# Context transposes of a pair loop as 64-row tiles in two phases

### What does this kernel compute?

```python
q = (query @ Wq + bq).reshape(B, Nq, H, D).transpose(0, 2, 1, 3)
k = (key_value @ Wk + bk).reshape(B, Nkv, H, D).transpose(0, 2, 1, 3)
v = (key_value @ Wv + bv).reshape(B, Nkv, H, D).transpose(0, 2, 1, 3)
attn = jnp.einsum('bhqd,bhkd->bhqk', q, k) * scale
attn = jnp.clip(attn, -CLAMP, CLAMP)
attn = jax.nn.softmax(attn, axis=-1)
x = jnp.einsum('bhqk,bhkd->bqhd', attn, v).reshape(B, Nq, Cq)
return x @ Wo + bo
```

### What was edited?

The six transposes of 128 x 128 become twelve of 64 rows, two at a time on the two halves of the array, in two phases of six. In the first phase each half writes one of banks 0 and 1, in the second the other. Each bank now holds three transposed tiles (384 columns) instead of four in one and two in the other. In the loop the first phase stands where the transposes stood; the second is issued behind `weigh` of the odd item. The readers on ScalarE and VectorE take the same 768 columns as two blocks.

```diff
-            psT = pb[:, 0:2, :].rearrange("p a n -> p (a n)")[:, 0:3 * KT * P]
+            psT = pb[:, 0:2, 0:3 * P]
-                        nc.scalar.activation(TR[k][:, 0, :], psT, ACT.Copy).then_inc(t_hi, 1)
+                        nc.scalar.activation(TR[k][:, 0, :].rearrange("p (a n) -> p a n", a=2), psT, ACT.Copy).then_inc(t_hi, 1)
-                        nc.vector.tensor_tensor(TR[k][:, 1, :], psT, TR[k][:, 0, :].bitcast(f32), ALU.subtract).then_inc(t_lo, 1)
+                        nc.vector.tensor_tensor(TR[k][:, 1, :].rearrange("p (a n) -> p a n", a=2), psT,
+                                                TR[k][:, 0, :].bitcast(f32).rearrange("p (a n) -> p a n", a=2), ALU.subtract).then_inc(t_lo, 1)
-                    def transpose_context(n, k, loads):
-                        pe.wait_ge(ctx_in[k], loads)
-                        reach(pe, k_lo, n * 2)
-                        for x in range(2):
-                            for t in range(KT):
-                                o = (x * KT + t) * P
-                                nc.tensor.transpose(psT[:, o:o + P], CXl[k][:, x, t, :], ident[:])
-                        for t in range(KT):
-                            o = HIGH + t * P
-                            last = nc.tensor.transpose(psT[:, o:o + P], CXh[k][:, t].rearrange("p x c -> p (x c)"), ident[:])
-                        last.then_inc(t_done, 1)
+                    def transpose_context(n, k, loads, phase):
+
+                        if phase == 0:
+                            pe.wait_ge(ctx_in[k], loads)
+                            reach(pe, k_lo, n * 2)
+                        else:
+                            pe.wait_ge(t_crossed, n + 1)
+                        apart(pe)
+                        tiles = [CXl[k][:, x, t, :] for x in range(2) for t in range(KT)]
+                        tiles += [CXh[k][:, t].rearrange("p x c -> p (x c)") for t in range(KT)]
+                        for m in range(3):
+                            for h in range(2):
+                                bank = h ^ phase
+                                o = psT[:, bank, m * P + 64 * h:m * P + 64 * h + 64]
+                                last = nc.tensor.transpose(o, tiles[3 * bank + m][ROWS[h]], ident[ROWS[h], ROWS[h]])
+                        last.then_inc(t_done if phase else t_crossed, 1)
...
                         scores(a + 1, 1, p, j, 0)
                         if before(p, NP - 2):
-                            transpose_context(p + 2, j, i * LOADS + 2 * LOADS)
+                            transpose_context(p + 2, j, i * LOADS + 2 * LOADS, 0)
                         if after(p, 0):
                             pe.wait_ge(pt_act, p * 3)
                             weigh(1, 1 - j, 1 if j else 3)
+                        if before(p, NP - 2):
+                            transpose_context(p + 2, j, i * LOADS + 2 * LOADS, 1)
                         if more:
                             values(p + 1, 1 - j, 0)
                         scores(a + 1, 1, p, j, 1)
```

More of the change, by code:

```diff
@@ L403, in perceiver_kernel @@
                      "pt_dve", "pv_done", "recip_done", "rst_ready", "pst_ready", "rt_done", "fin_step", "o_free",
-                     "w2_in", "w2_hi", "wo_in", "wo_hi", "pads", "k_crossed", "v_crossed", "pt_crossed")
+                     "w2_in", "w2_hi", "wo_in", "wo_hi", "pads", "k_crossed", "v_crossed", "pt_crossed", "t_crossed")
             (t_done, t_hi, t_lo, k_done, k_hi, k_lo, q_ready, key_ready, v_done, v_evac, s_done, clipped,
              neg_max_ready, exp_done, pl_copied, pt_done, pt_act, pt_dve, pv_done, recip_done, rst_ready, pst_ready,
-             rt_done, fin_step, o_free, w2_in, w2_hi, wo_in, wo_hi, pads, k_crossed, v_crossed, pt_crossed) = (sem(n, cross) for n in names)
+             rt_done, fin_step, o_free, w2_in, w2_hi, wo_in, wo_hi, pads, k_crossed, v_crossed, pt_crossed, t_crossed) = (sem(n, cross) for n in names)
             psK, psP, psS, psO, psM = (pb[:, 0, :], pb[:, 1, :]), (pb[:, 2, :], pb[:, 3, :]), (pb[:, 4, :], pb[:, 5, :]), pb[:, 6, :], pb[:, 7, :]
-            psT = pb[:, 0:2, :].rearrange("p a n -> p (a n)")[:, 0:3 * KT * P]
+            psT = pb[:, 0:2, 0:3 * P]
             w2_v = w2.rearrange("e (c p) n -> (e c) p n", p=P)
@@ L808, in _ @@
                     pe.wait_ge(pads, 1)
-                    transpose_context(0, 0, LOADS)
+                    transpose_context(0, 0, LOADS, 0)
+                    transpose_context(0, 0, LOADS, 1)
                     keys(0, 0, 0)
@@ L813, in _ @@
                     values(0, 0, 1)
-                    transpose_context(1, 1, LOADS)
+                    transpose_context(1, 1, LOADS, 0)
+                    transpose_context(1, 1, LOADS, 1)
                     def step(i, j, p):
```

### What did one profiled run look like?

The page is one execution under the profiler, slowest core; times in us unless marked ns, Lnnn a source line. Parts: engine busy times, 40 slices in busy tenths (PEclk is TensorE's granted clock), DMA queues, the critical chain, the costliest instruction groups (busy, mean ns, idle before and its releaser), DMA issues. The chain is left out here.

```text
span 731.0 us, 25011 instructions
## 1 busy us (share of the span) xinstructions
PE 643.2 (88%) x9034; PEld 535.8 (73%) x9034; DVE 551.5 (75%) x1212; ACT 432.1 (59%) x1138; POOL 290.6 (40%) x536
## 2 busy tenths in 40 slices
PE   3978999999999999999996599768999989998986
PEld 2757778788778788778785488646777767777774
DVE  5637888888888888888885486256888888888853
ACT  3537787877777878777876354532444544454422
POOL 5022454453354453354452312122445344544523
PEclk9989999999999999999998699967999999999989
DMA  7061111111112111112100000000000000000000
GB/s 204 0 188 32 46 51 50 35 44 30 42 50 50 36 43 32 40 50 50 29 8 2 16 1 1 1 2 1 9 8 14 7 7 7 14 7 7 8 16 15
DMA packets 46420, 22.92 MB, mean 31 GB/s; under 512 B 20850, under 2 KB 45876, under 8 KB 46388
## 3 DMA queue, kind: packets, MB, share of 16 engines
q1 hardware_dynamic: 46324, 22.49, 11.4%
q0 software_dynamic: 64, 0.00, 0.1%
HBM read 20.39 MB, written 2.10 MB: 31 GB/s over the span
## 5 line engine op out<-in xcount | busy, mean ns | idle before, releaser
L565 ACT ACTIVATE PR<-SC,neg_max 128x257 f32<-128x257 f32 x256 | 127.9, 508 | 2.5 <-DVE neg_max L618 2.5
L614 DVE TENSOR_SCALAR SC<-pb 128x514 f32<-128x514 f32 x128 | 88.5, 691 | 31.7 <-PE pb L766 30.9
L618 DVE TENSOR_REDUCE neg_max<-SC 128x2 f32<-128x514 f32 x128 | 86.4, 675 | 2.8
L486 POOL COPY PL<-PR 128x4 f32<-128x4 f32 x64 | 12.3, 193 | 186.3 <-ACT PR L565 186.3
L780 PE MATMUL pb<-ident,PR 64*128 64x64 f32 x1024 | 59.1, 232 | 22.0 <-DVE PTs L623 13.3
L572 ACT ACTIVATE PTs<-pb 128x512 f32<-128x512 f32 x96 | 53.9, 596 | 40.8 <-PE pb L780 40.8
L766 PE MATMUL pb<-KR,QB 64*128 64x258 f32 x768 | 74.0, 296 | 0.0
L780 PEld LDWEIGHTS pb<-ident,PR 64*128 64x128 f32 x1024 | 45.5, 140 | 35.4 <-issue 30.5
L766 PEld LDWEIGHTS pb<-KR,QB 64*128 64x128 f32 x768 | 56.3, 189 | 0.3 <-issue 0.3
L881 PE MATMUL pb<-W2h,HTh 128*128 128x512 f32 x128 | 55.5, 433 | 0.3 <-ACT weighted L1368 0.2
L1368 ACT ACTIVATE weighted<-pb,gw 128x256 f32<-128x256 f32 x64 | 26.7, 470 | 46.0 <-PE pb L881 46.0
(11 more groups left out here) (251 smaller groups left out, 1849.5 us busy)
## 6 DMA issues: line engine op xcount, KB each, us to landing
CXl<-in_ctx_dram SPq DMA_DIRECT2D x64, 128.0 KB, 2.5
CXh<-in_ctx_dram SPq DMA_DIRECT2D x64, 64.0 KB, 2.6
X<-in_x_dram SPq DMA_DIRECT2D x4, 512.0 KB, 8.0
OT<-in_L_ffn_w_dram SPq DMA_DIRECT2D x16, 128.0 KB, 2.1
out_dram<-X SPq DMA_DIRECT2D x16, 128.0 KB, 1.7
QT<-n_L_ffn_w_shared_in_dram SPq DMA_DIRECT2D x1, 512.0 KB
QT<-in_L_ffn_w_shared_dram SPq DMA_DIRECT2D x1, 512.0 KB
wqraw<-in_L_xattn_Wq_dram SPq DMA_DIRECT2D x1, 256.0 KB, 3.7
```

Of the source, the lines that this page charges most:

```text
L565: nc.scalar.activation(PR[k][:, g, :], SC[k][:, g, :], ACT.Exp, bias=neg_max[k][:, g:g + 1], accum_out=sums[par][:, g, k:k + 1]).then_inc( ...
L614: nc.vector.tensor_scalar(SC[k][:, 2 * c:2 * c + 2, :], pb[:, 4:6, 0:S], CLAMP, -CLAMP, ALU.min, ALU.max).then_inc(clipped, 1)
L618: nc.vector.tensor_reduce(neg_max[k][:, 2 * c:2 * c + 2], SC[k][:, 2 * c:2 * c + 2, :], AX.X, ALU.max, negate=True).then_inc(neg_max_ready, 1)
```

### What were the times without the change?

| | before |
|---|---|
| time, median of 3 (lowest to highest) | 729.78 us (725.7 to 731.65) |
| profiled execution: time, span | 732.86 us, 731.0 us |
| PE, PEld busy | 643.2 us (88%), 535.8 us (73%) |
| DVE, ACT, POOL busy | 551.5 us (75%), 432.1 us (59%), 290.6 us (40%) |

### Did it help?

The kernel needs nearly the same time, 0.44% more.

| | before | after |
|---|---|---|
| time, median of 20 and 20 runs | 731.42 us | 734.24 us |
| ratio after / before | | 1.0044, 95% interval 1.0029 to 1.0058 |
| profiled execution: time, span | 732.86 us, 731.0 us | 730.02 us, 728.3 us |
| PE busy, whole span | 643.2 us (88%) | 629.1 us (86%) |

The kernel became slower by 0.4%, some 3 us. The two profiled executions stand the other way round: single executions of one kernel differ by more than that (725.7 to 732.85 us before, 730.02 to 737.79 us after). So the difference is not read from the spans, but from the loop, where every two pairs take the same time to about 0.04 us once it is steady (from about 120 us on).

A forecast was written before the change was run, and what follows sets the result against it. TensorE was taken as busy nearly all the time, but held before the odd sums. Second phase 6 to 7.5 us, late clips 1 to 3, prologue under 1 back: 7 to 9 us on 729.8, so 737.5 us, between 731 and 744.

The forecast's parts named there:

- the main step: Pair loop: the second phase stands behind the odd item's sums and adds 6 to 7.5 us over 30 pairs.
- the second phase, placed behind the sums: Behind the odd item's sums: about 0.20 us more, perhaps 0.25 us with semaphore and nop, over 30 pairs 6 to 7.5 us.
- the first phase gives nothing back: Ahead of the odd sums: ScalarE's weight copy still ends at 209.47, sums start at about 209.64, only a longer hole.
- the later context makes VectorE's clips late in every second pair: Behind the odd sums: context about 0.8 us later, clips 0.1 to 0.2 us late, 1 to 3 us in all.
- The under 1 us that the prediction gave to the two calls ahead of the loop: In the prologue, ahead of the pair loop: the change gives back under 1 us.
- The rival forecast: Odd sums begin earlier behind a short first phase; TensorE regains 0.3 us a pair, about 721 us; chance of faster 0.06.

### Why was the prediction right, and where it was too high?

The main cause is shown. The kernel is slower because the second phase of the context transposes now stands behind the odd item's weighted sums, where nothing hides it. It lengthens the time from those sums to the next even ones by 0.18 and 0.20 us in two pairs. With two of its six tiles left (four tiles of each later context left out) two pairs took 21.89 us, as in the kernel before, and with its six tiles issued twice they took 22.52 us, against 22.13 us in the changed kernel.

The stretch from odd to even sums is longer in one pair of two (9.41 us before the change) than in the other (7.78 us). In the longer one the 0.18 us are TensorE time alone: ScalarE and VectorE still wait for TensorE there, 1.00 and 0.39 us. In the shorter one, two routes lead to the same delay: TensorE's values end 0.20 us later, and ScalarE, which gets the context later, reaches its copy of these values within 0.02 us of that time, where before it waited 0.41 us. That TensorE's time is enough by itself shows with three whole transposes in the place of the second phase: they took 0.47 us there, ScalarE was ready 0.11 us before TensorE let it begin, and both stretches grew by 0.46 and 0.48 us. What the lateness would cost there without any tiles behind the sums was not run.

The prediction forecast 737.5 us, a slowdown of 7 to 9 us, from three terms; measured were 734.24 us against 731.42 us, about 3 us. The direction and the main step were right. That the time lies near the forecast is partly luck: the forecast started from 729.8 us, the median of three runs, and the median of 20 lies 1.6 us higher; the change itself, 7.7 us by the forecast, came out 4.9 us smaller. Term by term:

- That the second phase, placed behind the sums, adds 0.20 to 0.25 us a pair, 6 to 7.5 us over 30 pairs: right in mechanism and nearly in size. It adds 0.18 to 0.20 us, 5.7 us over 30 pairs. The signal and the nop cost nothing that shows: the signal of the first phase has come before the sums end.
- That the first phase gives nothing back, because the sums are held until ScalarE has copied the odd item's transposed weights: right in one pair of two, and the step that failed in the other. There the transposes themselves wait until VectorE has read the keys out of the shared banks (0.3 us in 12 pairs of 26), so they end after the copy, and the sums began 0.17 us after the copy's end. With the shorter first phase they begin 0.05 us after it, and 0.11 us come back, 1.7 us over 15 pairs. The prediction took a wait of the weight load, seen in all 26 pairs, for proof that the sums were held by the copy. The matmul queue had no such wait in that stretch of the kernel before: it was still transposing. Where the last of two releasers is close to the other, the rows of both pairs have to be read, not one total.
- That the later context makes VectorE's clips late in every second pair, 1 to 3 us on top: the lateness came, but it was wrong to add it. The copy of the context begins 1.03 us after the sums instead of 0.21 or 0.32 us. In every second pair the clip behind it does hold TensorE's scores, by about 0.1 us (an estimate), and ScalarE's slack is gone: its wait for the values, 26.3 us in 26 pairs before, became 12.9 us in 13. But this runs beside the 0.20 us that TensorE needs there anyway, and not behind it. A copy held back to 0.79 us cost nothing, and one at 1.17 us, with the three whole transposes behind the sums, cost nothing beyond these. At 1.68 us it did cost, 1.16 us in two pairs, and then the scores waited 0.78 us for the clip.

So the sum is 5.7 - 1.7 + 0, or 4.0 us by these rounded terms, 3.7 us by the steps of the loop, and about 3 us by the runs. The under 1 us that the prediction gave to the two calls ahead of the loop was not measured by itself. That the transposes needed less TensorE time (10.25 us of busy time a pair became 10.02 us) did not matter: the time came free in front of the sums, where it turned into a wait for ScalarE of 9.2 us in 280 us of the loop.

The rival forecast, that the sums would begin earlier behind the short first phase, TensorE would get 0.3 us a pair back and the time would end near 721 us, fell with the same rows: the sums moved by 0.11 us in one pair of two.

Putting both phases ahead of the sums does not rescue the smaller tiles: it took 734.33 us, against 731.37 us of the kernel before beside it. The second phase must wait for the first, and in every second pair the odd sums then began 2.56 us after the even ones instead of 2.40 us. The Trainium skill, in "TensorEngine Tiling (Array Packing)", section "Gotcha 1: PSUM Pressure", says that different row tiles cannot use one PSUM bank at the same time and that software has to keep them apart. No run here tried to do without the two phases. What keeping the two phases apart costs is seen here: 0.37 us from the last tile of the first phase to the first of the second when nothing stands between, and nothing that shows when the sums do.

### What carries over to other kernels?

Work of a busy engine is only worth shortening where its end releases something. Look for what the next instruction really waits for, pair by pair: here a copy on ScalarE set the start of the sums in one pair, and the transposes by 0.12 us in the other. So of the transposes in front of the sums (six, 0.12 us apart) no more than 0.11 us in two pairs was won, and the copy stands in the way of more. And a piece moved out of such a hole to a place where the engine has no hole is paid for there: 0.08, 0.21 and 0.40 us of tiles behind the sums made two pairs take 21.89, 22.13 and 22.52 us. When such a move also makes another engine late, ask whether the two delays run one behind the other or side by side; here they ran side by side, and adding them made the forecast too high.

### What was not expected of the hardware?

- With the six whole transposes split three and three around the sums, the three behind them take 0.47 us to the next matmul (214.01 to 214.48), while they follow each other every 0.12 us among themselves (in the kernel before, four take 0.49 us, 208.83 to 209.32). Six 64-row tiles in the same place take 0.21 us. What the rest of the 0.47 us is stays open.
- With both phases ahead of the sums, the hand-over between them, a semaphore and a nop, takes 0.37 us from the start of the last tile of one to the start of the first tile of the other, nearly as long as twelve such tiles behind the sums (0.40 us).
